# A convolution layer's second-to-last residual addition goes from VectorE to ScalarE and GpSimd

## The chip, the cores and the metric

The kernel runs on the 8 cores of one Trainium2 chip, one image of the batch on each core. The cores don't talk to each other. The metric is the device time of the slowest core, in microseconds (us). The kernel before takes 316.33 us, the median of 3 runs (316.17 to 316.57).

## What is computed

```python
def _L0_conv_ref(x, w1, b1, w2, b2, cweight):
    P = 4
    h = jnp.einsum('bchw,oc->bohw', x, w1) + b1[None, :, None, None]
    h = jax.nn.gelu(h, approximate=False)
    y = jnp.einsum('bchw,oc->bohw', h, w2) + b2[None, :, None, None]
    b, c, H, W = y.shape
    y = y.reshape(b, c, H // P, P, W // P, P).transpose(0, 2, 4, 3, 5, 1)
    yf = jnp.fft.rfft2(y.astype(jnp.float32), axes=(3, 4), norm='ortho')
    yf = yf * (cweight[..., 0] + 1j * cweight[..., 1])
    y = jnp.fft.irfft2(yf, s=(P, P), axes=(3, 4), norm='ortho')
    ...
x = x + _L0_conv_ref(_gn(x), w1, b1, w2, b2, cweight)   # _gn: group norm, 32 groups
```

x is 8 x 64 x 256 x 256 in float32. A two-layer perceptron over the channels (64 to 256 to 64) is followed by a per-channel filter on 4 x 4 patches, and x is added to the result.

## The kernel before, in words

Each core holds its image in SBUF, in 64 chunks of 512 columns (`image`). First the image is loaded and VectorE gathers the statistics of the group norm. Then, for couples of chunks (`COUPLES` = 32), TensorE multiplies by w1 (`mm1`), ScalarE applies the gelu, TensorE multiplies by w2 (`mm2`), ScalarE copies y from PSUM (`copy_y`, L256), and VectorE transposes it back into `image` (`transpose`, L343).

The patch filter is a matmul by `wconv` on the transposed data. It works on `GROUPS` = 32 groups. A group's product z is in PSUM, and VectorE adds x onto it (`add_x`, L348) in the buffer `sum_of(n)`, into which SP has loaded x; SP then stores the sum to `out`. Groups 0 to 23 are convolved in bursts. Groups 24 to 27 take the 8 chunks 48 to 55, a quarter of the channels each, in `convolve` (L465); they share one PSUM buffer, `zps`. Groups 28 to 31 (from `FIRST_LAST` = 28 on) take the last 8 chunks in the same way. They can begin only when all chunks are transposed, so they run by themselves at the end, each in two steps (`STEPPED` = 2) of 512 columns: `convolve_step` on TensorE (L480), `add_x_stepped` on VectorE (L355). The 8 steps use four PSUM buffers in turn (`z_of_step`): two halves of `hps`, then `yps`, then `zps`.

The order of the work at the end is written out by hand, engine by engine. VectorE: both transpositions of the last couple, then `add_x(27)` on 1024 columns, then the 8 step additions of 512 columns. TensorE: `convolve(27)`, five idle matmuls into `hps` (L551), a wait for all transpositions, the 8 steps. Step 3 (in `zps`) waits for `add_x(27)`, and each later step for the addition that frees its buffer. ScalarE's last work is the copy of the last couple, in halves (L268). GpSimd has done nothing since the reciprocal deviation (L247). SP's queue takes its instructions in order: it waits for `add_x(27)`, stores group 27 in one transfer of 512 KB (L218), then waits for each step and stores its 256 KB (L231); at the end it waits for all stores (L235).

Of the kernel before, what the change touches and what calls it, by code (L numbers as in the profile page):

```python
# [9 lines left out]
ALU = mybir.AluOpType  # L10
ACT = mybir.ActivationFunctionType
# [8 lines left out]
NI = 2  # L20
CW = 512
CHUNKS = H // PATCH
# [9 lines left out]
IN_BURSTS = len(BURSTS) * NI  # L32
# [6 lines left out]
GROUPS = IN_BURSTS + len(SMALLS)  # L39
LAST = GROUPS - 1  # L40
FIRST_LAST = LAST + 1 - CL // PART
STEPPED = 2
STEP_BANKS = 4
EVERY = CHUNKS // GROUPS
RING = 4
SUMS = 8
# [19 lines left out]
TWO = 2  # L66
COUPLES = CHUNKS // TWO
# [33 lines left out]
def program(nc, x, xo, smalls, out):  # L101
    ctx = ExitStack()
    with ctx:
# [6 lines left out]
        def sem(name):  # L110
            return ctx.enter_context(nc.semaphore(name))
# [5 lines left out]
        ysb = sb("ysb", [P, 2, TWO, CW])  # L117
# [29 lines left out]
        xo_in = [sem(f"xo_in{n}") for n in range(SUMS)]  # L147
        x_out = [sem(f"x_out{n}") for n in range(SUMS)]
# [14 lines left out]
        transposed = sem("transposed")  # L163
        z_ready = sem("z_ready")
        z_added = sem("z_added")

        def turned(c):

# [12 lines left out]
        def z_of(n):  # L181

            return (yps, zps)[n % NI][:] if n < IN_BURSTS else zps[:]

        def z_of_step(n, step):

            k = (STEPPED * (n - FIRST_LAST) + step) % STEP_BANKS
            return (hps[:, 0], hps[:, 1], yps[:], zps[:])[k][:, :, 0:CW // STEPPED]

        def sum_of(n):  # L190

            first = (n - IN_BURSTS) * EVERY
            return sums[:, n % RING] if n < IN_BURSTS else image[:, first:first + EVERY]
# [3 lines left out]
        @block.sync  # L197
        def _(sp):
            def load(piece):
                first, chunks = LOADS[piece]  # L200
                of = slice(first, first + chunks)
                sp.dma_start(image[:, of], x[:, of]).then_inc(x_in[piece % IN_FLIGHT], 16)  # L202

            def load_sums(n):
                sp.dma_start(sum_of(n), xo[:, n]).then_inc(xo_in[n % SUMS], 16)

            for piece in range(IN_FLIGHT):
                load(piece)
            for piece in range(IN_FLIGHT, len(LOADS)):

                sp.wait_ge(x_in[piece % IN_FLIGHT], 16 * (piece // IN_FLIGHT))
                load(piece)
            for n in range(RING):
                load_sums(n)
            for n in range(FIRST_LAST):

                sp.wait_ge(z_added, n + 1)
                sp.dma_start(out[:, n], sum_of(n)).then_inc(x_out[n % SUMS], 16)  # L218
                if 1 <= n <= IN_BURSTS - RING:

                    sp.wait_ge(x_out[(n - 1) % SUMS], 16 * ((n - 1) // SUMS + 1))
                    load_sums(n - 1 + RING)
                for later, store in BEHIND.items():

                    if store == n:
                        load_sums(later)
            for n in range(FIRST_LAST, GROUPS):
                for step in range(STEPPED):

                    sp.wait_ge(z_added, FIRST_LAST + STEPPED * (n - FIRST_LAST) + step + 1)  # L230
                    sp.dma_start(out[:, n, step], sum_of(n)[:, step]).then_inc(x_out[n % SUMS], 16)  # L231
            for k in range(SUMS):
                stepped = sum(n % SUMS == k for n in range(FIRST_LAST, GROUPS))

                sp.wait_ge(x_out[k], 16 * (GROUPS // SUMS + stepped * (STEPPED - 1)))  # L235

        @block.gpsimd
        def _(pool):

            pool.wait_ge(small_in, 16)  # L240
            nc.gpsimd.tensor_tensor(scaled[:], cw.unsqueeze(2).broadcast_to([CH * FREQS, CL, POS]),  # L241
                                    beta.unsqueeze(1).broadcast_to([CH * FREQS, CL, POS]),
                                    ALU.mult).then_inc(scaled_ready, 1)

            pool.wait_ge(nhalf_ready, 1)
            pool.wait_ge(var_ready, 1)
            nc.gpsimd.tensor_tensor(rstd[:], var[:], nhalf[:], ALU.pow).then_inc(rstd_ready, 1)  # L247

        @block.scalar
        def _(act):  # L250
            def gelu(u):

                act.wait_ge(mm1_done, u + 1)
                nc.scalar.activation(hid[:, u % KEPT], h_of(u), ACT.Gelu,  # L254
                                     bias=b1[:, u % SETS:u % SETS + 1]).then_inc(gelu_done, 1)

            def copy_y(j):

                act.wait_ge(mm2_done, j + 1)
                if j >= 2:  # L260

                    act.wait_ge(transposed, TWO * (j - 1))
                if j < COUPLES - 1:
                    nc.scalar.activation(ysb[:, j % 2], y_of(j), ACT.Identity,  # L264
                                         bias=b2[:, 0:1]).then_inc(ycopied, TWO)
                else:
                    for a in range(TWO):
                        nc.scalar.activation(ysb[:, j % 2, a], yps[:, a], ACT.Identity,  # L268
                                             bias=b2[:, 0:1]).then_inc(ycopied, 1)

            act.dma_start(small[:], smalls).then_inc(small_in, 16)

            act.wait_ge(nhalf_ready, 1)
            nc.scalar.activation(spare[:], nhalf[:], ACT.Gelu)

            act.wait_ge(small_in, 16)
            act.wait_ge(taps_ready, 1)
            taps = zps[:, 0].rearrange("p (l o) -> p l o", o=POS)
            places = wconv[:].rearrange("p l (a o q) -> p a q l o", a=CH, o=POS)
            for n in range(SEL):  # L280
                last = nc.scalar.activation(places[:, n // 2, n % 2], taps, ACT.Copy, scale=sel[:, n:n + 1])  # L281
            last.then_inc(wconv_ready, 1)


            for u in range(LAG):
                gelu(u)
            for u in range(LAG, SETS * (BURST_PAIRS[0] + 1) + LAG):
                gelu(u)
                j, s = divmod(u - LAG, SETS)
                if s == SETS - 1:  # L290
                    copy_y(j)
            for j in BURST_PAIRS:
                for u in range(SETS * j + 6, SETS * j + 10):
                    gelu(u)
                copy_y(j + 1)
            for u in range(SETS * BURST_PAIRS[-1] + 10, COUPLES * SETS + LAG):
                if u < COUPLES * SETS:
                    gelu(u)
                j, s = divmod(u - LAG, SETS)
                if s == SETS - 1:  # L300
                    copy_y(j)

        @block.vector
        def _(dve):
# [43 lines left out]
            def add_x(n):  # L348

                dve.wait_ge(z_ready, n // NI + 1 if n < IN_BURSTS else n + 1 - IN_BURSTS // NI)  # L350
                dve.wait_ge(xo_in[n % SUMS], 16 * (n // SUMS + 1))
                part = sum_of(n)
                V.tensor_tensor(part, z_of(n), part, ALU.add).then_inc(z_added, 1)  # L353

            def add_x_stepped(n):  # L355

                dve.wait_ge(xo_in[n % SUMS], 16 * (n // SUMS + 1))
                for step in range(STEPPED):

# [6 lines left out]
            for piece, (first, chunks) in enumerate(LOADS):  # L366
# [4 lines left out]
                for c in range(first, first + chunks):  # L371
                    done = V.bn_stats(stats[:, HALF_CHUNK * c:HALF_CHUNK * (c + 1)], image[:, c])  # L372
# [12 lines left out]
            for j in range(COUPLES):  # L385
                n = IN_BURSTS + j - BURST_PAIRS[-1] - 2
# [5 lines left out]
                if j in BURST_PAIRS:  # L392
                    k = BURST_PAIRS.index(j)
                    add_x(NI * k)
                    add_x(NI * k + 1)
                transpose(j, 1)
            add_x(FIRST_LAST - 1)
            for n in range(FIRST_LAST, GROUPS):
                add_x_stepped(n)

# [1 line left out]
        def _(pe):  # L402
# [77 lines left out]
            def convolve_step(n, step):  # L480

                first, cl = SMALLS[n - IN_BURSTS]
                done = STEPPED * (n - FIRST_LAST) + step
                if done == 0:

                    pe.wait_ge(transposed, first + SMALL)
                if done >= STEP_BANKS - 1:

                    pe.wait_ge(z_added, FIRST_LAST + done - STEP_BANKS + 1)
                for j in range(PART // STEPPED):  # L490
                    m, h = divmod(j, HALVES)
                    l = cl + step * PART // STEPPED + j
                    for i in range(NI):
                        rows = slice(i * C, (i + 1) * C)
                        last = T.matmul(z_of_step(n, step)[h * C:(h + 1) * C, i, m * N:(m + 1) * N], wconv[rows, l],  # L495
                                        channel(first, SMALL, l, rows), start=True, stop=True)
                last.then_inc(z_ready, 1)
# [42 lines left out]
            n = IN_BURSTS  # L540
# [79 lines left out]
```

## Time and profile before

| | |
|---|---|
| Time before, median of 3 runs | 316.33 us (316.17 to 316.57) |
| The profiled execution's own time | 317.24 us |
| Its span, slowest core (core 4) | 315.4 us |
| Spans of the 8 cores | 313.5 to 315.4 us |
| TensorE matmul busy | 265.6 us (84%) |
| VectorE busy | 165.6 us (53%) |
| ScalarE busy | 174.9 us (55%) |
| GpSimd busy | 2.1 us (1%) |
| Moved by DMA | 51.11 MB, mean 162 GB/s |

Times in the rows are us from the span's start on core 4, unless another core is named. An instruction's line gives its start, its duration, the engine and line, and what it writes and reads. SPq is SP's DMA queue; its duration is the time that the issue takes, not the transfer. q1 is the queue of the loads and stores, q8 the queue that fetches instructions from memory; both run on the same 16 DMA engines. A window's DMA share is the mean busy share of these 16.

### The profile page before, as it was taken

The numbers are of one execution on the slowest core, as the hardware profiler recorded it, in microseconds if no ns is written. First come the engines' busy times: TensorE is split into PE (matmuls) and PEld (weight loads), VectorE is DVE, ScalarE is ACT, GpSimd is POOL, SyncE is SP. The second block draws the span as 40 slices with busy tenths as digits, with TensorE's granted clock in tenths as the row PEclk, the third lists the DMA queues.
The fourth block names the chain that finished last, engine by engine and source line by source line (L and its number), as shares of the span: only waits on it lengthen the run. The fifth ranks groups of instructions, "written<-read, shape, count | busy, mean of one in ns | idle before, by whom it ended". The sixth has DMA issues, their size and how long they took to land.

```text
span 315.3 us, 6584 instructions; the slowest of 8 cores (313.5 to 315.4 us)
## 1 busy us (share of the span) xinstructions
PE 265.6 (84%) x2942; PEld 108.0 (34%) x2942; DVE 165.6 (53%) x252; ACT 174.9 (55%) x167; POOL 2.1 (1%) x6
## 2 busy tenths in 40 slices
PE   0200068999999999999999999999999999999990
PEld 0000066833333333333333333333333333344470
DVE  0687979903444333344333366666666555474372
ACT  1300000088877778877787866666666665557710
POOL 0100000100000000000000000000000000000000
PEclk9999999999999999999999999999999999999996
DMA  7999999900000000000000035898898887898846
GB/s 177 300 339 340 336 337 305 304 5 2 2 0 2 0 2 3 0 2 0 2 0 2 2 133 156 258 271 258 268 266 256 257 264 241 194 356 220 201 181 241
DMA packets 12556, 51.11 MB, mean 162 GB/s; under 512 B 1392, under 2 KB 1392, under 8 KB 10608
## 3 DMA queue, kind: packets, MB, share of 16 engines
q1 hardware_dynamic: 12384, 50.34, 51.9%
q8 instruction: 23, 0.38, 0.5%
q10 hardware_dynamic: 144, 0.36, 0.4%
q14 instruction: 5, 0.04, 0.0%
HBM read 33.91 MB, written 16.78 MB: 161 GB/s over the span
## 4 chain that ended last, share of the span: by engine, by line
PE 79%; DMA 13%; DVE 4%; issue 1%; DVEq 1%; SPq 0%; ACT 0%
PE hps L423 35%; PE yps L439 26%; DMA image<-x 13%; PE zps L439 9%; PE yps L460 4%; PE hps L506 2%; DVE stats L372 2%; PE zps L460 1%; DVE image L362 1%; PE zps L476 1%; DVE image L346 1%; SPq L202 0%; DVEq L311 0%; PE hps L495 0%; DVE early L312 0%
## 5 line engine op out<-in xcount | busy, mean ns | idle before, releaser
L254 ACT ACTIVATE hid<-hps,small 128x1024 f32<-128x1024 f32 x127 | 139.1, 1116 | 87.3 <-PE hps L423 87.3
L423 PE MATMUL hps<-image,w1scaled 64*64 64x512 f32 x1016 | 128.0, 592 | 0.0
L346 DVE STREAM_TRANSPOSE image<-ysb 128x512 f32<-128x512 f32 x64 | 64.1, 1046 | 116.4 <-ACT ysb L264 114.0
L439 PE MATMUL yps<-hid,small 64*64 64x512 f32 x768 | 92.8, 589 | 0.0
L423 PEld LDWEIGHTS hps<-image,w1scaled 64*64 64x64 f32 x1016 | 37.4, 133 | 69.8 <-issue 65.1
L439 PEld LDWEIGHTS yps<-hid,small 64*64 64x64 f32 x768 | 29.6, 133 | 52.8 <-issue 51.3
L372 DVE BATCH_NORM_STATS2 stats<-image 128x6 f32<-128x512 f32 x64 | 39.2, 679 | 15.3 <-DMA image<-x 15.3
L506 PE MATMUL hps<-wconv 128*128 128x128 f32 x124 | 19.9, 320 | 30.4 <-DVE stats L372 30.4
L264 ACT ACTIVATE ysb<-yps,small 128x1024 f32<-128x1024 f32 x23 | 25.6, 1113 | 26.7 <-issue 26.7
L439 PE MATMUL zps<-hid,small 64*64 64x512 f32 x256 | 33.2, 589 | 0.0
L506 PEld LDWEIGHTS hps<-wconv 128*128 128x128 f32 x124 | 17.9, 218 | 33.7 <-issue 30.6
L341 DVE TENSOR_SCALAR image<-image,nmean 128x512 f32<-128x512 f32 x64 | 25.8, 445 | 0.0
L353 DVE TENSOR_TENSOR sums<-yps,sums 128x1024 f32<-128x1024 f32 x12 | 14.7, 1225 | 8.4 <-PE zps L460 8.4
L439 PEld LDWEIGHTS zps<-hid,small 64*64 64x64 f32 x256 | 9.8, 133 | 17.7 <-issue 17.7
L353 DVE TENSOR_TENSOR sums<-zps,sums 128x1024 f32<-128x1024 f32 x12 | 14.6, 1216 | 1.4 <-DMA sums<-xo 1.4
L460 PE MATMUL zps<-image,wconv 32*32 32x512 f32 (+1 forms) x256 | 15.1, 492 | 0.0
L460 PE MATMUL yps<-image,wconv 32*32 32x512 f32 (+1 forms) x256 | 14.9, 492 | 0.0
L501 PE MATMUL zps<-scaled,small 96*128 96x512 f32 x2 | 2.0, 1127 | 11.1 <-POOL scaled L241 11.1
L264 ACT ACTIVATE ysb<-zps,small 128x1024 f32<-128x1024 f32 x8 | 8.9, 1109 | 0.1
L460 PEld LDWEIGHTS yps<-image,wconv 32*32 32x32 f32 x256 | 4.8, 103 | 10.5 <-issue 9.7
L281 ACT ACTIVATE wconv<-zps,small 128x512 f32<-128x512 f32 x4 | 2.4, 693 | 10.6 <-PE zps L501 10.6
L353 DVE TENSOR_TENSOR image<-zps,image 128x1024 f32<-128x1024 f32 x4 | 4.8, 1190 | 0.0
(41 smaller groups left out, 39.3 us busy)
## 6 DMA issues: line engine op xcount, KB each, us to landing
image<-x SPq DMA_DIRECT2D x15, 1024.0 KB, 12.5
sums<-xo SPq DMA_DIRECT2D x24, 512.0 KB, 6.8
out<-sums SPq DMA_DIRECT2D x24, 512.0 KB, 6.2
image<-xo SPq DMA_DIRECT2D x8, 512.0 KB, 8.9
out<-image SPq DMA_DIRECT2D x4, 512.0 KB, 4.6
out<-image SPq DMA_DIRECT2D x8, 256.0 KB, 4.0
image<-x SPq DMA_DIRECT2D x1, 512.0 KB, 11.5
image<-x SPq DMA_DIRECT2D x2, 256.0 KB, 8.1
```

The lines of the kernel that those rows point to most:

```text
L254: nc.scalar.activation(hid[:, u % KEPT], h_of(u), ACT.Gelu, bias=b1[:, u % SETS:u % SETS + 1]).then_inc(gelu_done, 1)
L264: nc.scalar.activation(ysb[:, j % 2], y_of(j), ACT.Identity, bias=b2[:, 0:1]).then_inc(ycopied, TWO)
L341: V.tensor_scalar(image[:, c], image[:, c], nmean[:], None, ALU.add).then_inc(centred, 1)
L346: V.transpose(turned(TWO * j + a), ysb[:, j % 2, a]).then_inc(transposed, 1)
L353: V.tensor_tensor(part, z_of(n), part, ALU.add).then_inc(z_added, 1)
L362: V.tensor_tensor(part, z_of_step(n, step), part, ALU.add).then_inc(z_added, 1)
L372: done = V.bn_stats(stats[:, HALF_CHUNK * c:HALF_CHUNK * (c + 1)], image[:, c])
L423: last = T.matmul(h[there, i], w1scaled[own, s * C:(s + 1) * C], image[own, TWO * j + a], start=True, stop=True)
L439: last = T.matmul(y[own, h], w2[there, s], hid[there, u % KEPT, i], start=s == 0, stop=s == SETS - 1)
L460: last = T.matmul(z_of(NI * k + i)[q * SQ:(q + 1) * SQ, ch, m * n:(m + 1) * n], wconv[rows, l, ch * SQ:(ch + 1) * SQ], channel(first, chun ...
L476: last = T.matmul(z_of(n)[h * C:(h + 1) * C, i, m * N:(m + 1) * N], wconv[rows, cl + j], channel(first, SMALL, cl + j, rows), start=True, ...
L506: T.matmul(hps[:, 0, 0, 0:P], wconv[:, 0:2].rearrange("p l c -> p (l c)"), wconv[:, 2:4].rearrange("p l c -> p (l c)"), start=True, stop=True)
```

## The change

Group 27 (`BY_POOL`) leaves VectorE. After its last `copy_y`, ScalarE waits for the group's z and copies it from `zps` to `ysb` in two halves of 512 columns. GpSimd waits for each half and adds it onto x in `image`. SP stores each half by itself, 256 KB, when GpSimd has added it, and goes on to the step stores after both. VectorE goes from the last transposition to `add_x_stepped`. TensorE's step 3 waits for ScalarE's two copies, where it waited for the addition of group 27; the counts of `z_added` that follow are lower by one.

```diff
+BY_POOL = FIRST_LAST - 1
...
-            for n in range(FIRST_LAST):
+            for n in range(BY_POOL):
 
                 sp.wait_ge(z_added, n + 1)
...
+            for i in range(NI):
+
+                sp.wait_ge(pool_added, i + 1)
+                sp.dma_start(out[:, BY_POOL, i], sum_of(BY_POOL)[:, i]).then_inc(x_out[BY_POOL % SUMS], 16)
             for n in range(FIRST_LAST, GROUPS):
                 for step in range(STEPPED):
 
-                    sp.wait_ge(z_added, FIRST_LAST + STEPPED * (n - FIRST_LAST) + step + 1)
+                    sp.wait_ge(z_added, BY_POOL + STEPPED * (n - FIRST_LAST) + step + 1)
...
+            pool.wait_ge(xo_in[BY_POOL % SUMS], 16 * (BY_POOL // SUMS + 1))
+            for i in range(NI):
+
+                pool.wait_ge(z_copied, i + 1)
+                part = sum_of(BY_POOL)[:, i]
+                nc.gpsimd.tensor_tensor(part, ysb[:, COUPLES % 2, i], part, ALU.add).then_inc(pool_added, 1)
...
+            act.wait_ge(z_ready, BY_POOL + 1 - IN_BURSTS // NI)
+            act.wait_ge(transposed, CHUNKS - TWO)
+            for i in range(NI):
+                nc.scalar.activation(ysb[:, COUPLES % 2, i], z_of(BY_POOL)[:, i], ACT.Copy).then_inc(z_copied, 1)
...
-            add_x(FIRST_LAST - 1)
             for n in range(FIRST_LAST, GROUPS):
                 add_x_stepped(n)
...
-                if done >= STEP_BANKS - 1:
-
-                    pe.wait_ge(z_added, FIRST_LAST + done - STEP_BANKS + 1)
+                if done == STEP_BANKS - 1:
+
+                    pe.wait_ge(z_copied, NI)
+                if done >= STEP_BANKS:
+
+                    pe.wait_ge(z_added, BY_POOL + done - STEP_BANKS + 1)
```

## Rows read from the trace of the kernel before

**Rows 1.** Spans and granted clock of the cores, the slowest:
```profile
core 4: 315.4 us, clock 0.993
```

**Rows 2.** Last piece of the chain that ended last, from 300 us on:
```profile
309.41 0.60 DVE image L362
```

**Rows 3.** Instructions in order of time, computing engines, 296 to 316 us (start, duration):
```profile
301.28 1.05 PE L476 MATMUL zps<-image,wconv 64*64 64x128 f32 x32
...
301.53 1.27 ACT L268 ACTIVATE ysb<-yps,small 128x512 f32<-128x512 f32 x2 [1.46 <-PE yps L439]
302.25 1.92 DVE L346 STREAM_TRANSPOSE image<-ysb 128x512 f32<-128x512 f32 x2 [2.48 <-ACT ysb L268]
...
304.04 1.19 DVE L353 TENSOR_TENSOR image<-zps,image 128x1024 f32<-128x1024 f32 x1
...
304.32 1.10 PE L495 MATMUL hps<-image,wconv 64*64 64x128 f32 x32 [0.67 <-DVE image L346]
...
305.15 1.26 DVE L362 TENSOR_TENSOR image<-hps,image 128x512 f32<-128x512 f32 x2
...
305.65 0.65 PE L495 MATMUL zps<-image,wconv 64*64 64x128 f32 x16
...
309.33 0.67 DVE L362 TENSOR_TENSOR image<-zps,image 128x512 f32<-128x512 f32 x1
```

**Rows 4.** Issues on SP's queue in order of time, first three stores and the last:
```profile
305.25 0.34 SPq L218 DMA_DIRECT2D out<-image  x1
305.85 0.33 SPq L231 DMA_DIRECT2D out<-image  x1
306.44 1.72 SPq L231 DMA_DIRECT2D out<-image  x1
...
310.97 0.64 SPq L231 DMA_DIRECT2D out<-image  x1
```

**Rows 5.** The third store's issue on core 1 and on core 3:
```profile
305.03 0.99 SPq L231 DMA_DIRECT2D out<-image  x1
...
305.87 1.60 SPq L231 DMA_DIRECT2D out<-image  x1
```

**Rows 6.** Windows, last three columns: granted clock, DMA share, GB/s:
```profile
305.75:306.00 0.25, 0.25 (x17) 0.25 (x13) 0.25 (x2) 0.00 (x0) 0.00 (x0) 1.00 0.46 66
...
308.25:308.50 0.25, 0.08 (x4) 0.00 (x0) 0.25 (x1) 0.00 (x0) 0.00 (x0) 1.00 0.04 16
...
309.00:313.00 4.00, 0.00 (x0) 0.00 (x0) 1.00 (x2) 0.00 (x0) 0.00 (x0) 0.73 1.03 384
313.50:314.50 1.00, 0.00 (x0) 0.00 (x0) 0.00 (x0) 0.00 (x0) 0.00 (x0) 0.50 0.08 31
314.50:315.40 0.90, 0.00 (x0) 0.00 (x0) 0.00 (x0) 0.00 (x0) 0.00 (x0) 0.50 0.00 0
```

**Rows 7.** DMA queues, 305 to 315.4 us: packets, MB, share of 16 engines:
```profile
q1 hardware_dynamic: 1296, 2.62, 66.6%
```

**Rows 8.** Instruction fetch: whole span, then windows of 3 us, 298:301 and 305:308:
```profile
q8 instruction: 23, 0.38, 0.5%
...
q8 instruction: 1, 0.02, 1.9%
...
q8 instruction: 1, 0.02, 3.8%
```

**Rows 9.** Groups of GpSimd's instructions by line: busy us, mean ns:
```profile
L241 POOL TENSOR_TENSOR scaled<-small 96x512 f32<-96x512 f32 x1 | 1.1, 1088 | 9.8 <-DMA small<-smalls 9.8
L247 POOL TENSOR_TENSOR rstd<-var,nhalf 128x1 f32<-128x1 f32 x1 | 0.9, 865 | 49.9 <-DVE var L336 49.9
```

**Rows 10.** VectorE's instructions beside GpSimd's L241, in order of time:
```profile
10.06 2.47 DVE L372 BATCH_NORM_STATS2 stats<-image 128x6 f32<-128x512 f32 x4 [9.15 <-DMA image<-x]
```

**Rows 11.** Groups of ScalarE's instructions by line, whole span:
```profile
L281 ACT ACTIVATE wconv<-zps,small 128x512 f32<-128x512 f32 x4 | 2.4, 686 | 11.0 <-PE zps L501 11.0
...
L274 ACT ACT_TABLE_LOAD x1 | 1.3, 1283 | 1.2 <-PEq L598 1.2
```

More of the change, by code:

```diff
@@ L165, in program @@
         z_added = sem("z_added")
+        z_copied = sem("z_copied")
+        pool_added = sem("pool_added")
         def turned(c):
@@ L226, in _ @@
                         load_sums(later)
+            for i in range(NI):
+                sp.wait_ge(pool_added, i + 1)
+                sp.dma_start(out[:, BY_POOL, i], sum_of(BY_POOL)[:, i]).then_inc(x_out[BY_POOL % SUMS], 16)
             for n in range(FIRST_LAST, GROUPS):
                 for step in range(STEPPED):
-                    sp.wait_ge(z_added, FIRST_LAST + STEPPED * (n - FIRST_LAST) + step + 1)
+                    sp.wait_ge(z_added, BY_POOL + STEPPED * (n - FIRST_LAST) + step + 1)
                     sp.dma_start(out[:, n, step], sum_of(n)[:, step]).then_inc(x_out[n % SUMS], 16)
             for k in range(SUMS):
-                stepped = sum(n % SUMS == k for n in range(FIRST_LAST, GROUPS))
+                stepped = sum(n % SUMS == k for n in range(BY_POOL, GROUPS))
                 sp.wait_ge(x_out[k], 16 * (GROUPS // SUMS + stepped * (STEPPED - 1)))
```

## The prediction, made before the changed kernel ran

> **What bounds the kernel now.** I read the spans of the cores first, because the metric is the slowest: core 4 with 315.4 us [rows 1]; the rows are its own unless they name another. Next I read the chain that ended last. Its last piece is a VectorE addition of L362 that ends at 310.01 [rows 2]. The span ends 5.3 us later, so the chain doesn't name what fills the end: that is the stores. Third came the order of time in the last 14 us. VectorE's two transpositions end at 304.17, `add_x(27)` runs from 304.04 to 305.23, and the 8 step additions start 0.60 apart ((309.33 - 305.15) / 7), the last ending at 310.00 [rows 3]. TensorE starts its steps at 304.32 and needs about 0.44 for each (step 3 starts at 305.65; 1.33 / 3) [rows 3], so it feeds VectorE faster than VectorE adds.
>
> Last I read SP's issues and the DMA windows. Before 305.25 nothing is stored; then 512 KB and eight times 256 KB leave, 2.62 MB in all [rows 4, 7]. Once it runs, the stream is at its limit: 384 GB/s with all 16 engines busy from 309 to 313 [rows 6]. At that rate 2.62 MB take 6.8 us, and 256 KB take 0.68, more than the 0.60 in which VectorE adds them. So **the store stream bounds the end**, and VectorE only sets when it starts. Two defects lengthen it. The third store's issue takes 1.72 us where an undisturbed one takes 0.33 [rows 4], and at 308.25 the stream has dried up (16 GB/s) [rows 6]; core 1 and core 3 have the same stall, of 0.99 and 1.60 [rows 5]. And from 313.5 to 314.5 only 31 GB/s flow at a share of 0.08, little more than one engine of 16 [rows 6]: a single straggler. I take it to be the engine that fetched 16 KB of instructions just as the stream began: that fetch costs 3.8% x 16 x 3 us = 1.8 us of one engine, while one in a quieter window took 1.9% x 48 = 0.9 [rows 8]. The straggler ends near 314.5, about 1.1 us behind the other 15, which are through by some 313.4; the span ends at 315.4, 0.9 us after it [rows 1, 6].
>
> **The change part by part.**
>
> *ScalarE's copies.* Its last copy ends at 302.80 (301.53 + 1.27), and z of group 27 is complete at 302.33 (301.28 + 1.05) [rows 3]. A copy of 128x512 from PSUM took 686 ns [rows 11], so the halves are ready at 303.49 and about 304.15. There is one table load in the whole trace, at L274, ahead of both the copies of L281 and all gelus [rows 11]; so the copy costs no reload. ScalarE has nothing else to do. TensorE's step 3 needs both copies by 305.65 [rows 3]: they are 1.5 us early, cost zero. Without that cover each us of delay past 305.65 would delay steps 3 to 7 by as much, less the slack that the stream leaves.
>
> *GpSimd's additions.* No row shows a plain addition there. The nearest is L241, a two-input product of 96x512 in 1088 ns; L247, one element in 865 ns, shows that a fixed cost can be large [rows 9]. Bounds for 128x512: 0.67, VectorE's own addition of that size [rows 3], and 0.87 + 1.09 = 1.95, were the fixed cost to come on top. I take 1.15, near L241, the only row with as many elements on the engine itself. Half 0 is done at 303.5 + 1.15 = 304.65 (bounds 304.15 to 305.45), half 1 at 305.80 (304.85 to 307.4).
>
> *SP's queue.* It now waits for half 0, half 1, then step 0. Behind the wait for half 1 stand all eight step stores. Step 0's addition ends near 305.7, so it is held by about 0.45 (305.80 + 0.34 for issuing half 1, against 305.7). One more issue costs 0.33 [rows 4], beside running transfers.
>
> *VectorE.* It loses 1.19 us of `add_x(27)` but starts its steps only when TensorE has filled the first buffer: two steps end 1.10 after 304.32 and the first 0.44 before that [rows 3], so at 304.98, against 305.15. Its last addition ends at 309.85: it gains 0.15, no more.
>
> *The stream.* In the trace data flow about 0.75 us after an issue: the issue is at 305.25 [rows 4], and from 305.75 to 306 the flow is just beginning, 66 GB/s [rows 6]. Half 0, issued at 304.67, flows from 305.4 to 306.1, where before there was nothing: 0.68 us of work leaves the bounded stretch. Half 1, issued at 305.82, flows from 306.6. Nine transfers of 0.68 end at 306.6 + 6.1 = 312.7, provided that the issues keep up; step 0's is done at 306.5, and each is needed 0.68 after the one before, so they do. For the straggler I keep both ends. The fetch belongs to TensorE's instructions (23 fetches [rows 8], 2942 matmuls and as many weight loads: 256 instructions each), whose number and order don't change, so I put it at its old place, near 306, when half 0 is nearly out and half 1 hasn't begun. If it costs 0.9 it ends near 306.9, 0.3 after half 1 begins; if it interferes as before the lag is 1.1. The end is then 312.7 + 0.3 or 1.1, plus 0.9: 313.9 to 314.7, against 315.4. **The gain is 0.7 to 1.5 us**; I take 1.0, below the middle, since the overlap of half 0 with the fetch is the likelier half of it. The stall of the third issue should be gone, since in 306.2 to 306.5 only half 1 is under way, not 768 KB.
>
> The sum is made against the span of 315.4 in an execution of 317.24 us; the median of the runs is 316.33. What lies around the span (1.9 us) doesn't change, so I subtract 1.0 from the median: **315.3 us** (314.8 to 315.6). The other cores have the same order of work and would gain alike; the slowest stays the one with the latest start and the longest lag.
>
> **The rivals.**
>
> *The stall stays.* If the third store of a burst is held for a reason other than the bytes ahead of it, step 0's issue (306.16) takes 1.0 to 1.7 us, as on all three cores shown [rows 4, 5]. Its data come 0.4 later, at 307.6 to 308.3 (in the trace the issue ends at 308.16 and the flow is still down at 308.25 to 308.5 [rows 4, 6]), half 1 is out at 307.3, and eight transfers then end at 313.0 to 313.7; with the lag of 0.3 to 1.1 and 0.9 the span ends at 314.2 to 315.7, against 315.4. That is 315.1 to 316.6, likeliest 316.0: mostly no difference that can be told. For it: the stall is there on every core. Against: later stores issue in 0.64 [rows 4] with as much ahead of them.
>
> *Only VectorE's gain counts.* If the last stores follow the last addition by a fixed time, the 0.15 is all: 316.2. Against it: 31 GB/s at the end and a saturated stream before [rows 6].
>
> *GpSimd holds the stores (slower).* All step stores stand behind half 1 on SP. Before, fifteen engines end near 313.4; nine transfers and 0.75 of latency put the break-even for them at an issue of half 1 at 313.4 - 6.1 - 0.75 = 306.55, and with the straggler's lag of 1.1 gone, as it would be when the stream starts long after the fetch, at 307.65. From there each us costs one. At 2.6 us per half it is issued at 308.7 and the kernel takes 316.3 + 1.05 = 317.4. This could come from a large fixed cost [rows 9], or from VectorE, whose eight additions run back to back from 305.0: were GpSimd locked out by them, half 1 would end near 310, and the time be 316.3 + 2.35 = 318.7. Against it: L241 took its 1088 ns while VectorE ran statistics beside it, which took no longer than 0.62 each [rows 9, 10].
> The Trainium skill (SBUF — State Buffer, Who interferes with whom) says that a VectorE instruction with two SBUF inputs contends with a GpSimd instruction that reads SBUF, the second to start waiting for the whole of the first, and that one with at most one SBUF input doesn't. A step addition reads one input from PSUM and one from SBUF [rows 3], so by that rule nobody is locked out and the forecast stands; no row here shows GpSimd beside an addition with two inputs.
>
> **How the numbers follow.** Chances: the forecast 0.60, the stall stays 0.20, only VectorE's gain 0.08, GpSimd holds the stores 0.12. A difference of about 0.2%, 0.63 us, is the least that a measurement of this kernel can tell from none. Of the forecast, 0.05 falls short of that (its lower end is 0.7, before the runs' own spread). Of the stall, 0.03 is faster. So faster 0.58, same 0.31, slower 0.11 (0.01 of the slower rival ends within 0.2%). The range must leave out no more than 2 in 10: from 314.7, just under the forecast's low end, to 316.6, which takes in the stall; outside are most of the slower rival and some 0.07 at both ends.
>
> **What would show it.** In the trace of the changed kernel: two POOL additions of 1.0 to 1.3 us, the first from about 303.5, the second ending by 306; two stores of 256 KB ahead of the steps, 1.1 us apart; VectorE's steps from 305.0 with starts 0.60 apart; no issue above 0.7 us among the first four stores; windows at about 384 GB/s without a hole from 306.7 to 312.7. Wrong would be a POOL addition over 2 us, a step 0 stored after 307.5, or the old hole with the old straggler. A straggler of 1.1 us without a hole puts the time at 315.7.

## The result, and the profile after

The changed kernel takes 315.64 us, the kernel before 316.21 (medians of 20 runs each). Two executions of the changed kernel in a slower state are left out of the comparison; without them its median is 315.61. The ratio is 0.9981, 95% interval 0.9974 to 0.9987: 0.60 us or 0.19% faster. That is inside the range on record, with the forecast sign, and a little over half of the gain of 1.0 us; it is just under the 0.63 us that I had called the least that can be told.

The slowest core is again core 4. Cores' line, then instructions in order of time (start, duration), for [rows 1] and [rows 3]:

```profile
core 4: 314.3 us, clock 0.993
```

```profile
301.44 1.94 DVE L367 STREAM_TRANSPOSE image<-ysb 128x512 f32<-128x512 f32 x2 [2.47 <-ACT ysb L283]
...
301.88 1.08 ACT L322 ACTIVATE ysb<-zps 128x512 f32<-128x512 f32 x2
302.62 2.51 POOL L262 TENSOR_TENSOR image<-ysb,image 128x512 f32<-128x512 f32 x2 [241.31 <-ACT ysb L322]
...
303.53 1.10 PE L518 MATMUL hps<-image,wconv 64*64 64x128 f32 x32 [0.69 <-DVE image L367]
...
304.33 1.29 DVE L383 TENSOR_TENSOR image<-hps,image 128x512 f32<-128x512 f32 x2 [0.94 <-PE hps L518]
...
308.52 0.68 DVE L383 TENSOR_TENSOR image<-zps,image 128x512 f32<-128x512 f32 x1
```

The transpositions end at 303.38, 0.8 us earlier than in the profile before. That comes from the loads at the start and is no effect of the change: from VectorE's last statistics to the end of the transpositions both traces take 244.8 us, and the profiled execution of the kernel before, with 317.24 us, was 1.0 us over its median. So I compare from the end of the last transposition. VectorE's steps start 0.95 after it where they started 0.98 after it, and the last ends 5.82 after it (309.20 - 303.38) where it ended 5.83 after it (310.00 - 304.17): VectorE waits for TensorE instead (0.94 idle, released by PE). What the change does for VectorE is worth nearly nothing, 0.01 us where 0.15 was forecast. GpSimd's groups by line (busy us, mean ns), for [rows 9]:

```profile
L262 POOL TENSOR_TENSOR image<-ysb,image 128x512 f32<-128x512 f32 x2 | 2.5, 1281 | 241.3 <-ACT ysb L322 241.3
```

SP's issues in order of time, for [rows 4], then windows (granted clock, DMA share, GB/s last), for [rows 6], and the instruction fetch in 304 to 307, for [rows 8]:

```profile
303.93 0.34 SPq L233 DMA_DIRECT2D out<-image  x1
305.16 0.33 SPq L233 DMA_DIRECT2D out<-image  x1
305.54 0.43 SPq L238 DMA_DIRECT2D out<-image  x1
306.02 1.05 SPq L238 DMA_DIRECT2D out<-image  x1
307.11 0.43 SPq L238 DMA_DIRECT2D out<-image  x1
...
309.85 0.65 SPq L238 DMA_DIRECT2D out<-image  x1
```

```profile
305.50:305.75 0.25, 0.25 (x19) 0.25 (x13) 0.25 (x2) 0.00 (x0) 0.00 (x0) 1.00 0.31 82
...
307.25:307.50 0.25, 0.25 (x12) 0.04 (x4) 0.25 (x2) 0.00 (x0) 0.00 (x0) 1.00 0.50 180
...
308.00:312.00 4.00, 0.00 (x0) 0.00 (x0) 1.20 (x3) 0.00 (x0) 0.00 (x0) 0.76 1.03 380
312.50:313.50 1.00, 0.00 (x0) 0.00 (x0) 0.00 (x0) 0.00 (x0) 0.00 (x0) 0.50 0.07 25
```

```profile
q8 instruction: 1, 0.02, 2.0%
```

Three things are to be seen. Half 0 leaves 1.2 us before half 1, and the stream has a gap between them. The stall isn't gone: it now takes the fourth issue (1.05) where it took the third (1.72), and the flow dips again, to 180 GB/s. And the straggler of one engine's rate (25 GB/s) is there, but shorter. The fetch took 2.0% x 48 = 0.96 us, where it had taken 1.8.

### The profile page after: what moved, and what is told of

Read it like the earlier page. It is cut to its first block, busy times and chain, and to the rows that moved or that the text cites. A ratio compares the mean times of both kernels' runs of the same rounds, so it can differ in the third digit from the quotient of the medians.

```text
span 314.3 us, 6589 instructions; the slowest of 8 cores (312.1 to 314.3 us)
## 1 busy us (share of the span) xinstructions
PE 265.9 (85%) x2942; PEld 108.2 (34%) x2942; DVE 164.6 (52%) x251; ACT 175.6 (56%) x169; POOL 4.7 (1%) x8
## 4 chain that ended last, share of the span: by engine, by line
PE 79%; DMA 13%; DVE 4%; DVEq 1%; issue 1%; SPq 0%; ACT 0%
PE hps L443 35%; PE yps L459 26%; DMA image<-x 13%; PE zps L459 9%; PE yps L480 4%; PE hps L529 2%; DVE stats L393 2%; DVE image L383 1%; PE zps L480 1%; PE zps L496 1%; DVE image L367 1%; SPq L205 0%; DVEq L332 0%; PE hps L518 0%; DVE early L333 0%
## 5 line engine op out<-in xcount | busy, mean ns | idle before, releaser
L529 PE MATMUL hps<-wconv 128*128 128x128 f32 x124 | 20.2, 323 | 29.8 <-DVE stats L393 29.8
L262 POOL TENSOR_TENSOR image<-ysb,image 128x512 f32<-128x512 f32 x2 | 2.5, 1281 | 241.3 <-ACT ysb L322 241.3
```

Of the source, the lines that this page charges most:

```text
L529: T.matmul(hps[:, 0, 0, 0:P], wconv[:, 0:2].rearrange("p l c -> p (l c)"), wconv[:, 2:4].rearrange("p l c -> p (l c)"), start=True, stop=True)
```

## The experiments

The table gives, for each kernel, times worked out from the instructions and DMA packets of its trace, in us after the end of the last transposition, as means of the 8 cores, from one traced execution of each kernel: when the last instruction fetch that reaches into the tail begins; the longest issue of a store; until when at least four packets of data are under way at once (the stream); when the last packet ends; and the straggler's lag, which is the difference. The ratio is that to the kernel before, with its 95% interval. The four runs marked * were made on a chip that granted TensorE a clock of 0.89 on the average where the others granted 0.97 to 0.999; the kernel before takes 350.88 us there, and their ratios are to that.

```
kernel                        fetch  issue  stream  last   lag   ratio (95%)
before                         1.81   1.41   9.15   10.24  1.08  1
after (the change)             2.41   1.20   9.28    9.71  0.43  0.9981 (0.9974 to 0.9987)
e1_before_fetch_moved          4.23   1.39   9.13   10.29  1.16  1.0017 (1.0009 to 1.0026)
e2_after_fetch_moved           2.83   1.78   9.73   10.42  0.70  1.0022 (1.0011 to 1.0032)
e3_halves_on_vector            2.39   0.94   8.66    9.84  1.18  0.9978 (0.9969 to 0.9987)
e4_half_each                   2.32   1.06   8.70    9.80  1.10  0.9989 (0.9979 to 0.9999)
e5_before_fetch_ahead  *       5.27   1.45   9.21   10.77  1.56  1.0024 (1.0013 to 1.0036)
e6_after_fetch_ahead   *       5.37   1.32   9.22   10.55  1.33  1.0017 (1.0005 to 1.0028)
e7_halves_fetch_ahead  *       5.22   1.40   9.29   10.57  1.28  1.0016 (1.0005 to 1.0027)
e8_after_one_store     *       1.97   1.28   9.75   10.08  0.33  1.0002 (0.9992 to 1.0011)
e9_before_fetch_early          1.28   1.16   9.09    9.44  0.34  0.9974 (0.9964 to 0.9984)
e10_halves_fetch_early         1.19   1.36   9.29    9.61  0.32  0.9982 (0.9973 to 0.9991)
e11_after_fetch_early          1.15   0.81   9.21    9.56  0.35  0.9978 (0.9970 to 0.9986)
e12_before_fetch_earlier      (below) 0.73   8.95    9.10  0.15  0.9983 (0.9972 to 0.9994)
```

The first two rows name the question. The last packet comes 0.53 earlier, which is nearly the measured gain (0.60). The stream gains nothing (9.15, 9.28); the straggler's lag gains all of it (1.08, 0.43). In both kernels the long issue ends shortly after the fetch ends (median 0.38 us before, 0.37 after), and so it does in the runs below but e12 (medians of 0.32 to 0.54). So my **theory** became: the instruction fetch makes both, the stall of a store that is issued while it runs and the lag of the engine that it runs on; and the change gains because its fetch begins in the gap between the halves. (The trace doesn't name the engine of a packet. That the straggler is the engine of the fetch is read from its rate and from what moves the lag.) The **rivals**: the stall comes from what is queued ahead ("burst"), or the gain from VectorE's relief ("offload").

**Moving the fetch, first try.** TensorE's instructions are fetched in blocks, so instructions added earlier should move the fetch. e1 (from the kernel before) and e2 (from the change) add 50 idle matmuls while TensorE waits during the loads:

```diff
             pe.wait_ge(wconv_ready, 1)
+            idle(50)
             for c in range(PACED):
```

> The kernel before, with 50 idle matmuls more on TensorE while it waits during the loads (100 instructions, so the instruction fetch that fell about 1.8 us after the last transposition comes 100 instructions, about 1.5 us, earlier in the tail). Theory 'fetch': the fetch holds up both the third store's issue and one DMA engine, so with it gone from the stream's start the issue takes under 0.7 us, the straggler is at most 0.3 us behind, and the DMA ends about 9.0 us after the last transposition where it ended 9.6 to 10.8: about 315.0 against 316.2 us. Rival 'burst': the stall comes from the 768 KB already queued, and the straggler from the engine itself; both stay and the time stays at 316.2. The idle matmuls themselves cost nothing by either theory, since TensorE waits there.

> The changed kernel with the same 50 idle matmuls. Theory 'fetch': the stall of the fourth store (1.0 to 1.4 us) goes, the nine transfers from half 1 on run without a hole, and the DMA ends 1.76 + 0.75 + 6.2 = 8.7 to 9.0 us after the last transposition (9.7 in the changed kernel): about 314.9 us, 0.7 below the changed kernel. Rival 'burst': the fourth issue still stalls by 1 us and the time stays at 315.6.

The edit missed its aim, and still told. In e1 one fetch came 1.6 us ahead of the end of the last transposition, harmless, but there was a further one (24 in all, 23 before), 4.2 us after it. SP's issues on core 4, whose transpositions end at 303.18, and the fetch in 306 to 309:

```profile
304.27 0.34 SPq L218 DMA_DIRECT2D out<-image  x1
304.86 0.33 SPq L231 DMA_DIRECT2D out<-image  x1
305.46 0.46 SPq L231 DMA_DIRECT2D out<-image  x1
306.06 0.54 SPq L231 DMA_DIRECT2D out<-image  x1
306.66 0.69 SPq L231 DMA_DIRECT2D out<-image  x1
307.39 1.64 SPq L231 DMA_DIRECT2D out<-image  x1
309.08 0.43 SPq L231 DMA_DIRECT2D out<-image  x1
```

```profile
q8 instruction: 1, 0.02, 2.6%
```

The same stores with the same 768 KB queued: the third issue takes 0.46 instead of 1.72, and the stall sits on the sixth, where the fetch now is. "Burst" falls: 768 KB queued are not enough for a stall. The lag stays at 1.16. In e2 the fetch moved only from 2.4 to 2.8, out of the gap and into the stream, and the lag and the stall both grew. The totals are only partly explained: e1 is 0.17% (0.5 us) slower than the kernel before with a last packet 0.05 later, e2 0.22% slower than it with one 0.18 later (0.71 later than in the change). In both traces the stretch from VectorE's last statistics to the last transposition takes the same 244.8 us, so what is missing lies ahead of it, in the loads. There both differ from the kernel before in two more things: the first fetch comes at 28 to 31 us, beside the loads, where it came at 60 to 62, and the clock granted to TensorE is 0.50, its lower level (1.2 GHz), for 10 to 14 us from 32 to 36 on (core 4 of e1: 35.0 to 45.2, after the added matmuls had run until 29.8), where it was 1.00. Whether either costs the rest was not tried.

**Half 0 early without GpSimd.** e3 lets VectorE add group 27 in halves; e4 gives half 0 to ScalarE and GpSimd as in the change and half 1 to VectorE, in its idle 0.9 us. The diff is a part of e3's; e4 starts from the change, and VectorE adds half 1 alone:

```diff
+            for i in range(NI):
+                sp.wait_ge(z_added, BY_HALVES + i + 1)
+                sp.dma_start(out[:, BY_HALVES, i], sum_of(BY_HALVES)[:, i]).then_inc(x_out[BY_HALVES % SUMS], 16)
...
-            add_x(FIRST_LAST - 1)
...
+            for i in range(NI):
+                part = sum_of(BY_HALVES)[:, i]
+                V.tensor_tensor(part, z_of(BY_HALVES)[:, i], part, ALU.add).then_inc(z_added, 1)
```

> The kernel before with group 27 still added by VectorE, but in two halves of 512 columns, each stored by itself; nothing on ScalarE or GpSimd. Theory 'stream' (the end is set by when the store stream starts, and by what holds it): half 0 is stored 0.55 us after the last transposition instead of 1.08, so about 0.5 us is gained, as much as the change gained (0.6), or more, up to 1.1 if the stall falls where enough is queued: 315.1 to 315.7 us. Rival 'offload' (the gain of the change is VectorE's work taken away): nothing is taken from VectorE here, its steps start 0.1 later for one more instruction, so 316.2 to 316.4.

> GpSimd adds half 0 as in the change, VectorE adds half 1 itself in the 0.9 us in which it waits for TensorE's first step. Both halves are then stored 0.5 to 0.6 us after the last transposition, where the change stores half 1 at 1.76. Theory 'stream': ten transfers without a gap from 0.55 + 0.75, end 8.1 plus the fetch's lag of about 1.0: 9.1 after the last transposition against 9.7 in the change, so about 315.0 us, and close to the halves on VectorE alone. Rival 'offload': VectorE has 0.67 us more to do than in the change, its steps may start later, and the time lies at 315.6 to 316.0.

e3's first issues on core 4, whose transpositions end at 302.44:

```profile
302.99 0.34 SPq L230 DMA_DIRECT2D out<-image  x1
303.58 0.33 SPq L230 DMA_DIRECT2D out<-image  x1
304.18 0.33 SPq L235 DMA_DIRECT2D out<-image  x1
304.78 0.33 SPq L235 DMA_DIRECT2D out<-image  x1
305.38 0.87 SPq L235 DMA_DIRECT2D out<-image  x1
```

Nothing is taken from VectorE, and e3 gains 0.22%, as much as the change: "offload" falls. It gains by the other term: its first store is issued 0.55 after the transpositions and its stream ends 0.49 earlier (8.66), while the fetch lies in the stream and the lag stays at 1.18. (Its total gains 0.7 us, its last packet 0.40; the rest is not explained.) e4 has the same tail within 0.05 (9.80, 9.84); its ratio is 0.1% worse, but the two intervals overlap. e4 missed what was expected of it, an end at 9.1 and about 315.0 us: with 315.81 its time lies where "offload" had put it, though not for its reason, since VectorE's steps start no later than in the change (0.94 us after the transpositions in both). GpSimd is not needed for any of the gain.

**Taking half 0's store away.** e8 is the change with one store of 512 KB after both halves:

```diff
-            for i in range(NI):
-
-                sp.wait_ge(pool_added, i + 1)
-                sp.dma_start(out[:, BY_POOL, i], sum_of(BY_POOL)[:, i]).then_inc(x_out[BY_POOL % SUMS], 16)
+            sp.wait_ge(pool_added, NI)
+            sp.dma_start(out[:, BY_POOL], sum_of(BY_POOL)).then_inc(x_out[BY_POOL % SUMS], 16)
```

> The changed kernel, but with group 27 stored in one transfer of 512 KB after both of GpSimd's halves. It takes away half 0's early transfer and leaves all else. Theory 'stream': the stream of ten units starts at 1.76 + 0.75 where the kernel before starts at 1.08 + 0.75; the fetch falls ahead of it as in the change, so the straggler is 0.5 behind instead of 1.1. Together 0.68 later and 0.6 nearer: about 316.3 us, 0.7 above the change. Rival 'offload': the gain is VectorE's relief, and 315.6 us stays.

As "stream" had it: ratio 1.0002, no gain left. VectorE is relieved as in the change, and the time is that of the kernel before. The stream ends later than before (9.75), the lag is a third (0.33), and the two terms nearly cancel.

**Moving the fetch with narrow matmuls.** The five idle matmuls ahead of the steps give way to m narrow ones of the steps' shape, which should move the fetch in the tail and nothing earlier (`m` stands for the number). e5, e6 and e7 have m = 42, e9, e10 and e11 26, e12 34; they start from the kernel before (e5, e9, e12), from the change (e6, e11) and from e3 (e7, e10):

```diff
-            idle(IDLE_END)
+            for j in range(m // NI):
+                for i in range(NI):
+                    T.matmul(hps[j % HALVES * C:(j % HALVES + 1) * C, 0, i, 0:N], wconv[i * C:(i + 1) * C, 0],
+                             channel(sum(BATCHES), SMALL, 0, slice(i * C, (i + 1) * C)), start=True, stop=True)
```

> The kernel before; in place of the five idle matmuls ahead of the steps (10 instructions) TensorE makes 42 narrow ones of the steps' own shape (84 instructions, about as long). So the fetch comes 74 instructions, about 1 us, earlier in the tail: from about 0.7 us after the last transposition, ahead of the store stream that flows from 1.8. Theory 'fetch': no store's issue takes over 0.7 us, the straggler is at most 0.3 us behind, the DMA ends about 8.9 us after the last transposition (10.2 in the kernel before, mean of the cores): about 315.1 against 316.3 us. Rival 'place': the fetch only moves the stall to another store and the straggler is the same wherever the fetch lies: 316.3.

> The changed kernel with the same 42 narrow matmuls. Theory 'fetch': half 1's nine transfers run from 1.76 + 0.75 without a hole and without a straggler, end about 8.8 us after the last transposition: about 315.1 us, no better than the kernel before with the same edit, because what the change gains without the fetch is only half 0's 0.68 less the 0.68 by which half 1 is later than the old first store. Rival 'offload': the change keeps its 0.6 us over the kernel before with that edit: 314.5.

> Group 27 in two halves on VectorE, each stored by itself, with the same 42 narrow matmuls. Theory 'stream': the stream starts at 0.55 + 0.75 us and runs through: the DMA ends about 8.2 to 8.5 us after the last transposition, about 314.6 us, the fastest so far. Where the fetch (from 0.7 to 1.7) still reaches into half 0's transfer, the straggler is 0.4 behind: 315.0. Rival 'place': 315.5, as without the narrow matmuls.

All three missed the aim in the same way as e1: there was one more fetch, about 5.3 us after the transposition, when TensorE's steps are about done; the stall sat on one of the late stores, the lag was 1.3 to 1.6. On this chip the 42 matmuls also ran on past the transpositions: VectorE's first step starts 1.36 to 1.55 after them in the mean, where it started 0.97 after them in the kernel before. They only repeat that both follow the fetch: e6 has the change whole and no gain at all, and its last fetch is no longer in the gap.

> The kernel before with 26 narrow matmuls (52 instructions) in place of the five idle ones (10). With 100 and with 74 instructions more the last fetch but one lay near the last transposition, but a further one was made about 4 to 6 us after it, at the end of TensorE's program; 42 more should leave none there, and put the last one at 0.3 to 1.2 us after the last transposition, ahead of the stream that flows from 1.8. Theory 'fetch': no store's issue over 0.8 us, the straggler at most 0.3 us behind, the DMA ends 9.0 us after the last transposition (10.2 in the kernel before): 1.1 us or 0.35% faster than before. Rival 'place' (a straggler and a stall come wherever the fetch lies): within 0.1% of before.

> Group 27 in two halves on VectorE, each stored by itself, with the same 26 narrow matmuls. Theory 'fetch' with 'stream': the stream flows from 1.3 us on, the fetch is over by then or shortly after; the DMA ends 8.3 to 8.7 us after the last transposition, where the same kernel without the edit ended at 9.8: 1.6 us or 0.5% faster than before, and faster than the change. Rival 'place': 0.2% faster than before, as without the edit.

> The changed kernel with the same 26 narrow matmuls. Theory 'fetch': nothing holds the nine transfers from half 1 on, the DMA ends 8.8 to 9.0 us after the last transposition, the same as in the kernel before with this edit: 0.35% faster than before, so that the change itself would be worth nothing once the fetch is out of the way. Rival 'offload': it stays 0.2% ahead of the kernel before with this edit.

With 26 no further fetch came, and the last began at 1.28 (e9) instead of 1.81. SP's first issues of e9 on core 4 (transpositions end at 302.73), and the fetch in 303 to 306:

```profile
303.81 0.34 SPq L218 DMA_DIRECT2D out<-image  x1
304.41 1.15 SPq L231 DMA_DIRECT2D out<-image  x1
305.60 0.46 SPq L231 DMA_DIRECT2D out<-image  x1
```

```profile
q8 instruction: 1, 0.02, 2.7%
```

The stall now takes the second issue, half a us earlier, like the fetch. The lag falls from 1.08 to 0.34 in the mean and the last packet comes 0.80 earlier; the kernel before, with group 27 on VectorE in one piece, gains 0.26%, at least as much as the change. On top of that edit the change gains nothing (e11: 0.22%, intervals overlap). All three missed their numbers. e9 and e11 were expected to end at 9.0 and at 8.8 to 9.0, e9 with no issue over 0.8; they ended at 9.44 and 9.56, for the fetch still reached into the stream, whose data flow from 1.9 in e9 and from 1.36 in e11. e10 was expected at 8.3 to 8.7 and ended at 9.61: its stream starts at 1.3, and the fetch of 1.19 to 2.5 holds the second or third store just there, so the early start is lost again (stream 9.29, against 8.66 in e3). Its lag fell as expected, from 1.18 to 0.32.

e11 also shows that a fetch alone doesn't hold a store. On core 4 (transpositions end at 302.31) the fetch runs from 303.60 to 304.96; half 1's issue lies in the middle of it and takes 0.33, and only the next one is held:

```profile
304.09 0.33 SPq L233 DMA_DIRECT2D out<-image  x1
304.47 0.87 SPq L238 DMA_DIRECT2D out<-image  x1
```

The same is seen on five of e11's cores, with 256 KB issued ahead; and on seven cores of e6 the very first store, with nothing ahead of it, takes 0.34 within a fetch. So the stall seems to need both the fetch and stores queued; how many was not tried.

> The kernel before with 34 narrow matmuls (68 instructions) for the five idle ones, 16 instructions more than in the run with 26. The fetch should begin 0.7 to 1.2 us after the last transposition (1.0 to 1.6 with 26, 1.7 to 1.9 in the kernel before) and be over at about 1.9, as the stream begins. Theory 'fetch': the stall of a store's issue shrinks to under 0.6 us, the straggler's lag to under 0.3, and the DMA ends 9.0 to 9.2 us after the last transposition (9.4 with 26, 10.2 before): 0.3 to 0.4% faster than before. If TensorE's program asks for one more fetch at its end, as with 42 narrow ones, the stall is at one of the last stores instead, the DMA ends at 10.2 to 10.6, and the time is that of before or 0.1% above. Rival 'filler' (it is the narrow matmuls that help, not where the fetch lies): the same 0.26% as with 26.

On six cores the fetch began 0.08 to 0.25 us ahead of the end of the last transposition, and was over before the stream began; on cores 1 and 6 it came 1.06 after it. Core 4 and core 6, issues of the first stores:

```profile
303.43 0.34 SPq L218 DMA_DIRECT2D out<-image  x1
304.02 0.33 SPq L231 DMA_DIRECT2D out<-image  x1
304.62 0.46 SPq L231 DMA_DIRECT2D out<-image  x1
305.22 0.54 SPq L231 DMA_DIRECT2D out<-image  x1
305.81 0.62 SPq L231 DMA_DIRECT2D out<-image  x1
```

```profile
304.31 0.34 SPq L218 DMA_DIRECT2D out<-image  x1
304.91 1.06 SPq L231 DMA_DIRECT2D out<-image  x1
306.01 0.45 SPq L231 DMA_DIRECT2D out<-image  x1
```

Core 4 has no stall at all, core 6, with its fetch in the way, one of 1.06: the same program, told apart by the fetch alone. The last packet of cores 1 and 6 comes little or no later for it (9.03 and 9.29; 8.89 to 9.21 on the six): there too the fetch is over by 2.05, when the data have just begun to flow. Windows of core 4 (transpositions end at 302.34):

```profile
306.00:310.00 4.00, 0.51 (x16) 0.27 (x12) 2.18 (x4) 0.00 (x0) 0.00 (x0) 1.00 1.03 378
311.00:311.50 0.50, 0.00 (x0) 0.00 (x0) 0.00 (x0) 0.00 (x0) 0.00 (x0) 0.99 0.28 90
311.50:312.50 1.00, 0.00 (x0) 0.00 (x0) 0.00 (x0) 0.00 (x0) 0.00 (x0) 0.50 0.00 0
```

No straggler follows 311.5, and the last packet ends at 9.10, as expected (9.0 to 9.2): 1.14 us earlier than before. The total doesn't follow: 0.17% instead of 0.36%, so the time alone can't tell it from "filler" (0.26%, inside the interval). The span does follow: the slowest core's is 313.20 us in the median of the 11 executions compared, against 314.55 in the 14 of the kernel before beside them. What comes back is the time around the span, 2.85 us in the median (1.79 to 3.25) against 1.85 (1.73 to 1.92); in every other kernel here its median is 1.78 to 1.86. So about 1.0 us reappears there. In the profiled execution (316.51 us, span 313.5) three cores fetch once more 12 us after the transposition, when the last store is done. That this late fetch is the cause is argued, not shown.

## Why the prediction was right, and where it was not

- **The stream bounds the end; VectorE's gain is small**: right. VectorE's 1.19 us became 0.01 at its last addition; e8 and e3 show from both sides that its work doesn't count.
- **ScalarE's copies cost nothing**: right; 602 ns each, no table load, done 0.4 us before the transpositions end.
- **GpSimd**: 1.28 us an addition, 1.15 forecast. With quicker copies, half 1 is stored 1.78 after the transposition (305.16 - 303.38), 0.13 later than forecast (305.82 - 304.17). The rival that GpSimd holds the stores, at 306.55 or later on that scale, never came near. By the Trainium skill (SBUF — State Buffer, Who interferes with whom) a VectorE addition with only one of its inputs in SBUF doesn't contend with GpSimd; the trace agrees: GpSimd's second addition runs to 305.13, beside VectorE's first two, which take 692 and 681 ns, and the other six, with GpSimd idle, take 681 as well.
- **"The stall of the third issue should be gone, since ... only half 1 is under way, not 768 KB"**: wrong, and the step that failed. The stall comes with the fetch; 768 KB queued don't make it (e1). It moved to the fourth issue, so the stream didn't end at 8.5 (312.7 - 304.17) but at 9.28, about as before. Of these 0.75 us half 1 is 0.13 later than forecast; the rest is the hole that stayed. Against the kernel before, half 0's 0.68 us is eaten by half 1, which is issued 0.70 later than the first store was (1.78, 1.08). I had the fetch in hand as the straggler's cause and didn't see that its end and the stall's end lie 0.4 us apart in the trace of before, on most cores. The rival that the stall stays was right in this, though it isn't the third of a burst as such that is held.
- **The straggler's lag, 0.3 to 1.1**: right in size, 0.43 in the mean, and it carries the whole gain. The reason, a fetch that falls partly between the halves, held only in part. It did not lie "at its old place": it began 2.41 after the transposition, not 1.81, with TensorE's instructions unchanged. That is still in the gap, but half 1's data flow from 2.6, so most of its 1.00 us lies beside them. Nor is it the shorter fetch (1.00 us in the mean, 1.44 before) that cuts the lag: in e3 the fetch begins at 2.39 and takes 1.01, the stream has no gap there, and the lag is 1.18. What the lagging engine makes up while the stall starves the others (180 GB/s at 307.25) may be the rest; this was not tried. That the fetch began in the gap was luck as far as the forecast goes, though perhaps not chance: where the first store is issued at 0.55 (the change, e3, e4) it begins at 2.32 to 2.41, where it is issued at 1.08 or 1.78 (before, e8) at 1.81 and 1.97, so half 0's transfer may itself have held it. No run tried this.
- **The sum**: 0.7 from the stream and 0 to 0.8 from the straggler were forecast, 1.0 taken; 0 and 0.65 came, less 0.13 for the stream's later end.

## What to carry to other kernels

Where the last microseconds are a stream of stores, look beside it for what else uses the DMA engines: moving one 16 KB instruction fetch by 0.5 us was worth 0.26% to this kernel (e9), taking an operation of 1.2 us from VectorE nothing. The place of the fetch shifts with the count of TensorE's instructions and, in the change, shifted without it; so an edit that seems to do nothing can win 0.26% (e9) or lose 0.17% (e1), and an edit that seems to win may only have moved the fetch; compare the two traces for it before crediting the edit. An operation taken off an engine that then waits for another (here VectorE for TensorE) is worth only the wait that is left over.

## What the runs showed of the hardware that was not expected

- A DMA issue on SP's queue that meets an instruction fetch, with stores queued ahead of it, mostly ends only after the fetch. In the kernels other than e12 the longest issue ends 0.15 to 0.87 us after the last fetch on 100 of 104 cores, on half of them 0.35 to 0.40 after it, whichever store it is (second, third, fourth, sixth or later). With nothing ahead (e6), or 256 KB on five cores of e11, an issue takes 0.33 to 0.34 us in the middle of a fetch.
- A fetch of 16 KB in the tail takes 0.88 to 1.82 us: 0.93 to 1.35 with no store under way (six cores of e12), 1.0 in the mean beside a full stream in e1 and e3, up to 1.82 where the stream begins (before). Stores at one engine's rate then end 1.1 to 1.2 us behind the others (before, e1, e3). The Trainium skill (DMA: Bandwidth & Descriptors, Queues, rings and completion order) says that each engine takes turns between the queues it has work for; by that a fetch beside stores should be the longer one, which 1.82 fits and 1.0 doesn't, so no run here settles it.
- The further fetch at the end of TensorE's program comes or not with a few instructions more, and in e12 on some cores and not on others.
- GpSimd adds 128x512 in float32 in 1.27 to 1.29 us in each trace that has it, whether VectorE works beside it all the while (e4) or for 0.14 us of it (e6, core 0).
